# Four token-mixing layers: K, V and R in three fp32r passes, the recurrence's output as one quotient, norms and bounds on ScalarE, and a new order of work

## The diff under test

- K, V and R: inputs and weights are split into a high fp32r half (a copy by ScalarE) and a low one (a subtraction by VectorE), and each product takes three fp32r passes. The products with Wo, Wcr and Wcv stay fp32.
- Both norms' scaling of rows goes from VectorE (`normalise`) to ScalarE, with a shift that GpSimd works out; the two opening norms of the first layer become one, with the second variance worked out from the first.
- The bounds of the exponents go from VectorE to ScalarE as Relu with a bias. The output is one quotient with weights exp(TOP - relu(...)) in place of the blend by tanh.
- The steps are laid out anew: the narrow product runs three steps behind, the wide one and the second norm two, R and the output product one. x has six slots. Each use of a PSUM pair waits by name for its last reader (`freed`).
- Raw weights are staged in one shared buffer, and split in the first steps of each layer.

The core of the diff (in the PE, ACT and DVE queues the lines of the new version; of the old ones only three pieces of VectorE's queue):

```diff
-SLOTS = 5
+SLOTS = 6
+LEAD = 5
+
+TOP = 40.0
...
+        k_w = halves("k_w", [P, CB, C])
+        v_w = halves("v_w", [P, CB, C])
+        r_w = halves("r_w", [P, CB, C])
+        o_w = sb("o_w", [P, CB, C])
+        ck_w = halves("ck_w", [P, CB, F])
+        cr_w = sb("cr_w", [P, CB, C])
+        cv_w = sb("cv_w", [P, FB, C])
+
+
+        w_raw = sb("w_raw", [P, CB * F])
+        raw_k, raw_v, raw_r, raw_o = [w_raw[:, a * CB * C:(a + 1) * CB * C] for a in range(4)]
+        raw_ck, raw_cr = w_raw[:], w_raw[:, 0:CB * C]
...
+            for s in range(LEAD):
+                step(s, True, 0, s)
+            with engine.Fori(LEAD, SEQS - 2) as i:
                 step(i, True)
             step(SEQS - 2, False)
             step(SEQS - 1, False)
             with engine.Fori(1, LAYERS - 1) as l:
+                for s in range(LEAD):
+                    step(SEQS * l + s, False, l, s)
+                with engine.Fori(LEAD, SEQS) as s:
                     step(SEQS * l + s, False)
+            for s in range(LEAD):
+                step(STEPS - SEQS + s, False, LAYERS - 1, s)
+            with engine.Fori(STEPS - SEQS + LEAD, STEPS - 2) as i:
                 step(i, False)
+            for i in range(STEPS - 2, STEPS + LEAD - 2):
...
+            def step(i, first, l=0, s=None):
+                n = i - 3
+                if inside(n):
+                    pe.wait_ge(squared0, n + 1)
+                    pe.wait_ge(squared1, n + 1)
+                    pe.wait_ge(squared2, n + 1)
+                    pe.wait_ge(squared3, n + 1)
+                    freed(pe, (relu3, n), (gated2, n - 1))
+                    pe.wait_ge(cv_w_loaded, 16 * (n // SEQS) + 16)
+                    token_major(pairs[2], kf, cv_w, FB, (0,))
+                    token_major(pairs[2], kf, cv_w, FB, (1,))
+                n = i - 2
+                if inside(n):
+                    pe.wait_ge(xn2, n + 1)
+                    freed(pe, (y_ready, n + 1), (relu2, n - 1), (th_ready, n), (h2_ready, n - 1))
+                    transposes(pairs[1], xd2).then_inc(tr2, 1)
+                n = i - 3
+                if inside(n):
+                    token_major(pairs[2], kf, cv_w, FB, (2,))
+                    token_major(pairs[2], kf, cv_w, FB, (3,)).then_inc(cv_done, 1)
+                n = i - 1
+                if inside(n):
+                    pe.wait_ge(r_lo, n + 1)
+                    freed(pe, (h2_ready, n - 1), (y_ready, n), (relu2, n - 2), (th_ready, n - 1))
+                    pe.wait_ge(r_w_split, n // SEQS + 1)
+                    channel_major_split(pairs[1], r_w, r_x, (0, 1)).then_inc(r_done, 1)
+                n = i - 2
+                if inside(n):
+                    pe.wait_ge(k2_lo, n + 1)
+                    freed(pe, (th2_ready, n - 1), (h1_ready, n + 1), (relu0, n - 1))
+                    pe.wait_ge(ck_w_split, n // SEQS + 1)
+                    channel_major_split(pairs[0], ck_w, xk2, (0, 1)).then_inc(ck_done0, 1)
+                    freed(pe, (v_copied, n + 1), (x_mid, n), (relu1, n - 1))
+                    channel_major_split(pairs[3], ck_w, xk2, (2, 3)).then_inc(ck_done1, 1)
+                n = i
+                if inside(n):
+                    pe.wait_ge(xn1, n + 1)
+                    freed(pe, (relu0, n - 2), (th2_ready, n - 3), (h1_ready, n - 1))
+                    transposes(pairs[0], xd1).then_inc(tr1, 1)
+                n = i - 2
+                if inside(n):
+                    freed(pe, (th_ready, n + 1), (h2_ready, n), (y_ready, n + 1), (relu2, n - 1))
+                    channel_major_split(pairs[1], ck_w, xk2, (4, 5)).then_inc(ck_done2, 1)
+                    freed(pe, (gated2, n - 1), (relu3, n - 1))
+                    channel_major_split(pairs[2], ck_w, xk2, (6, 7)).then_inc(ck_done3, 1)
+                    pe.wait_ge(r2_mixed, n + 1)
+                    freed(pe, (h1_ready, n + 2), (relu0, n), (th2_ready, n - 1))
+                    pe.wait_ge(cr_w_loaded, 16 * (n // SEQS) + 16)
+                    token_major(pairs[0], xd2, cr_w, CB, range(TT)).then_inc(cr_done, 1)
+                n = i - 1
+                if inside(n):
+                    pe.wait_ge(rw_ready, n + 1)
+                    freed(pe, (relu1, n - 1), (v_copied, n), (x_mid, n - 1))
+                    pe.wait_ge(o_w_loaded, 16 * (n // SEQS) + 16)
+                    token_major(pairs[3], rw, o_w, CB, range(TT)).then_inc(wo_done, 1)
+                n = i
+                if inside(n):
+                    pe.wait_ge(k_lo, n + 1)
+                    freed(pe, (relu2, n - 2), (th_ready, n - 1), (h2_ready, n - 2), (y_ready, n - 1))
+                    pe.wait_ge(k_w_split, n // SEQS + 1)
+                    channel_major_split(pairs[1], k_w, k_x, (0, 1)).then_inc(k_done, 1)
+                    pe.wait_ge(v_lo, n + 1)
+                    freed(pe, (x_mid, n - 1), (relu1, n - 2), (v_copied, n - 1))
+                    pe.wait_ge(v_w_split, n // SEQS + 1)
+                    channel_major_split(pairs[3], v_w, v_x, (0, 1)).then_inc(v_done, 1)
 
...
+            def weights_high(w, raw, loaded, high, used, l):
+                act.wait_ge(loaded, 16 * l + 16)
                 if later(l):
+                    act.wait_ge(used, SEQS * l)
+                act.activation(flat(w[0]), raw, ACT.Identity).then_inc(high, 1)
...
+            def step(i, first, l=0, s=None):
+                n = i - 3
+                if inside(n):
+                    act.wait_ge(cr_done, n + 1)
+                    if later(n):
+                        act.wait_ge(x_done, n)
+                    act.activation(th2[:], flat(pairs[0]), ACT.Tanh, scale=0.5).then_inc(th2_ready, 1)
+                n = i - 2
+                if inside(n):
+                    if later(n):
+                        act.wait_ge(cr_done, n)
+                    held_act(2, scale2, n + 1)
+                    rows = flat(xd2).rearrange("p (t c) -> p t c", t=TT)
+                    for t in range(TT):
+                        last = act.activation(rows[:, t, :], slot(n)[:, t, :], ACT.Identity,
+                                              bias=shift2[:, t:t + 1], scale=rstd2[:, t:t + 1])
+                    last.then_inc(xn2, 1)
+                n = i - 1
+                if inside(n):
+                    act.wait_ge(y_ready, n + 1)
+                    if later(n):
+                        act.wait_ge(bb_ready, n)
+                    for cb in range(CB):
+                        last = act.activation(e2b[:, cb, :], y[:, cb, :], ACT.Relu, bias=col(DECAY, n, cb), scale=-1.0)
+                    last.then_inc(fall_arg, 1)
+                if s == 1:
+                    weights_high(r_w, raw_r, r_w_loaded, r_w_high, r_done, l)
...
+                    act.wait_ge(fall_arg, n + 1)
+                    act.activation(e2b[:], e2b[:], ACT.Exp, scale=-1.0).then_inc(e2b_ready, 1)
...
+                    act.wait_ge(k2_mixed, n + 1)
+                    if later(n):
+                        act.wait_ge(ck_done3, n)
+                    act.activation(xk2[0][:], raw_a[:], ACT.Identity).then_inc(k2_hi, 1)
...
+                    act.wait_ge(rise_arg, n + 1)
+                    act.activation(e1b[:], e1b[:], ACT.Exp, scale=-1.0).then_inc(e1b_ready, 1)
+                    for cb in range(CB):
+                        last = act.activation(y[:, cb, :], y[:, cb, :], ACT.Relu, bias=col(FIRST, n, cb), scale=-1.0)
+                    last.then_inc(first_arg, 1)
+                    act.wait_ge(first_arg, n + 1)
+                    act.activation(y[:], y[:], ACT.Exp, bias=top[:], scale=-1.0).then_inc(first_ready, 1)
+                n = i
+                if inside(n):
+                    if later(n):
+                        act.wait_ge(r_mixed, n)
+                    held_act(1, scale1, n + 1)
+                    rows = flat(xd1).rearrange("p (t c) -> p t c", t=TT)
+                    for t in range(TT):
+                        last = act.activation(rows[:, t, :], slot(n)[:, t, :], ACT.Identity,
+                                              bias=shift1[:, t:t + 1], scale=rstd1[:, t:t + 1])
+                    last.then_inc(xn1, 1)
+                n = i - 2
+                if inside(n):
+                    act.wait_ge(ck_done0, n + 1)
+                    if later(n):
+                        act.wait_ge(cv_done, n)
+                    act.activation(wide(0), flat(pairs[0]), ACT.Relu).then_inc(relu0, 1)
+                n = i - 1
+                if inside(n):
+                    act.wait_ge(r_done, n + 1)
+                    if later(n):
+                        act.wait_ge(gated, n)
+                    act.activation(th[:], pairs[1][:], ACT.Tanh, scale=0.5).then_inc(th_ready, 1)
...
+                    act.wait_ge(tr1, n + 1)
+                    for cb in range(CB):
+                        last = act.activation(h1[:, cb, 1:], pairs[0][:, cb, :], ACT.Identity,
+                                              bias=col(LN1B, n, cb), scale=col(LN1W, n, cb))
```

(187 more changed lines are left out.)

712 lines of the change are left out of this document (307 added, 405 removed).

## The computation

```python
x = layernorm(x, ln0_w, ln0_b)                  # x: (16, 512, 256), normalised once before
for l in range(4):
    h = layernorm(x, ln1_w[l], ln1_b[l]); hh = time_shift(h)
    xk, xv, xr = (h * m[l] + hh * (1 - m[l]) for m in (tmk, tmv, tmr))
    k, v = xk @ Wk[l].T, xv @ Wv[l].T
    sr = sigmoid(xr @ Wr[l].T)
    x = x + (sr * wkv(time_decay[l], time_first[l], k, v)) @ Wo[l].T
    h = layernorm(x, ln2_w[l], ln2_b[l]); hh = time_shift(h)
    xk, xr = h * cmk[l] + hh * (1 - cmk[l]), h * cmr[l] + hh * (1 - cmr[l])
    kf = square(relu(xk @ Wck[l].T))            # 256 -> 1024
    x = x + sigmoid(xr @ Wcr[l].T) * (kf @ Wcv[l].T)

def wkv(w, u, k, v):                            # w = -exp(time_decay); per channel, over time
    ww = u + kk; qq = maximum(pp, ww); e1 = exp(pp - qq); e2 = exp(ww - qq)
    out = (e1 * aa + e2 * vv) / (e1 * bb + e2)
    ww2 = pp + w; qq2 = maximum(ww2, kk); e1b = exp(ww2 - qq2); e2b = exp(kk - qq2)
    aa, bb, pp = e1b * aa + e2b * vv, e1b * bb + e2b, qq2
```

## The kernel as it stood

| | us | share |
|---|---|---|
| median of three runs | 3347.53 | |
| the profiled execution | 3346.58 | |
| its span | 3344.8 | |
| TensorE matmul (PE) busy | 3131.8 | 94% |
| TensorE weight load (PEld) busy | 2371.3 | 71% |
| VectorE (DVE) busy | 2848.7 | 85% |
| ScalarE (ACT) busy | 1618.7 | 48% |
| GpSimd (POOL) busy | 175.5 | 5% |

### Its profile

How to read it: one execution, slowest core, us unless ns; L and a number is a source line. 1 busy time by engine, 2 the same in 40 slices (tenths; PEclk the granted TensorE clock), 3 DMA queues, 4 the chain that set the end, 5 groups by cost and what they waited for, 6 DMA issues and landing times. The chain is left out here.

```text
span 3344.8 us, 45764 instructions
## 1 busy us (share of the span) xinstructions
PE 3131.8 (94%) x16384; PEld 2371.3 (71%) x16384; DVE 2848.7 (85%) x5091; ACT 1618.7 (48%) x1846; POOL 175.5 (5%) x119
## 2 busy tenths in 40 slices
PE   2899999999999999999999999999999999968779
PEld 1676777777777777777777777777777777746456
DVE  7999999998888898889888888898888888645556
ACT  1444534444555545554545555455554445434254
POOL 1001001000000000000000000000000000000000
PEclk8999999999999999999999999999999999989899
DMA  2000000001100000001000000011000000043544
GB/s 77 7 19 25 25 13 25 25 19 44 42 25 25 25 25 25 25 28 63 19 19 25 25 25 25 25 53 38 25 25 25 19 19 19 19 143 121 183 135 138
DMA packets 116098, 141.30 MB, mean 42 GB/s; under 512 B 4400, under 2 KB 111280, under 8 KB 112944
## 3 DMA queue, kind: packets, MB, share of 16 engines
q1 hardware_dynamic: 116016, 140.14, 12.8%
HBM read 89.80 MB, written 50.33 MB: 42 GB/s over the span
## 5 line engine op out<-in xcount | busy, mean ns | idle before, releaser
L283 PE MATMUL pair<-wcv_w,kf 128*128 128x256 f32 x4096 | 905.1, 379 | 3.7 <-ACT kf L382 3.7
L283 PEld LDWEIGHTS pair<-wcv_w,kf 128*128 128x128 f32 x4096 | 773.2, 190 | 133.4 <-issue 34.1
L275 PE MATMUL pair<-xk_hi,wck_w_hi 128*128 128x512 f32 x1024 | 411.5, 402 | 5.3 <-DVE xk_lo L598 5.3
L275 PE MATMUL pair<-xk_hi,wck_w_lo 128*128 128x512 f32 x1024 | 399.4, 390 | 0.0
L275 PE MATMUL pair<-xk_lo,wck_w_hi 128*128 128x512 f32 x1024 | 399.4, 390 | 0.0
L283 PE MATMUL pair<-wo_w,rw 128*128 128x256 f32 x1024 | 259.3, 411 | 64.7 <-DVE rw L641 64.7
L371 ACT ACTIVATE h<-pair,par 128x512 f32<-128x512 f32 x256 | 185.1, 774 | 265.2 <-PE pair L293 259.7
L415 ACT ACTIVATE th<-pair 128x1024 f32<-128x1024 f32 x64 | 65.5, 1023 | 499.7 <-PE pair L266 499.7
L398 ACT ACTIVATE v_sb<-pair 128x1024 f32<-128x1024 f32 x64 | 65.5, 1023 | 471.7 <-PE pair L266 471.7
L283 PEld LDWEIGHTS pair<-wo_w,rw 128*128 128x128 f32 x1024 | 211.7, 208 | 105.9 <-issue 71.1
L382 ACT ACTIVATE kf<-kf 128x1024 f32<-128x1024 f32 x256 | 271.1, 1059 | 8.1
(11 more groups left out here) (104 smaller groups left out, 4831.5 us busy)
## 6 DMA issues: line engine op xcount, KB each, us to landing
x_mem<-x SPq DMA_DIRECT2D x64, 512.0 KB, 2.9
x<-x_mem SPq DMA_DIRECT2D x48, 512.0 KB, 3.9
ring<-w_in SPq DMA_DIRECT2D x16, 1024.0 KB, 4.9
x<-x_in SPq DMA_DIRECT2D x16, 512.0 KB, 3.9
xa<-x_mem SPq DMA_DIRECT2D x16, 512.0 KB, 4.0
inner<-x_in SPq DMA_DIRECT2D x16, 512.0 KB, 5.5
x_mem<-xa SPq DMA_DIRECT2D x16, 512.0 KB, 6.2
ring<-x_mem SPq DMA_DIRECT2D x16, 512.0 KB, 4.2
```

Source lines behind the costliest of these rows:

```text
L275: last = pe.matmul(pair[:, j, :], w[a][:, cb, m * P:(m + 1) * P], inp[b][:, cb, :], start=cb == 0 and a + b == 0, stop=cb == CB - 1 and (a ...
L283: last = pe.matmul(pair[:, t // 2, (t % 2) * C:(t % 2 + 1) * C], inp[:, b, t * P:(t + 1) * P], w[:, b, :], start=b == 0, stop=b == nb - 1)
```

## Timing with the edit

New time over old: 0.9594, so faster.

The kernel after the change took 3211.12 us (median of 4 runs, 3209.33 to 3212.66), the kernel before 3346.97 us: a ratio of 0.9594, 95% interval 0.9577 to 0.9610.

The account below looks back on a forecast made before the run. It took TensorE as the limit in the layers, waiting for VectorE in the first. From 3347.5 us: -129 products, -40 first-layer waits, -10 start, +38 hand-offs, +15 layers' edges = 3222 us, range 3165 to 3300.

Parts of the forecast that it names:

- The cheaper products: K, V and R in every step: 12 fp32r passes each instead of fp32, saving 2.0 us a step, 129 us over 64 steps.
- The first layer: First layer: TensorE waits for VectorE, which loses one of two opening norms; most of 43 us goes, 40 in the sum.
- the prediction's rival: Every step: ScalarE and VectorE hand-offs hold TensorE 4 us or more, 256 us over 64 steps; about 3440 us, slower 0.07.
- The loss by hand-offs in every step: TensorE's products wait for results ScalarE hands over, with about one operation of slack: 0.6 us a step lost, 38 us.
- What moved: Work per step: VectorE about 4 us less, ScalarE some 12 us more, from 22.7 to 35 of 41.7 us.
- Layers' edges and the deeper pipeline: At the layers' edges: splitting weights and a deeper pipeline cost 15 us.
- The start: Start of the kernel: shortens by some 10 us.
- The forecast of slower: Whole kernel: in-order queue over 80% busy and hand-offs hold TensorE 4 us or more a step; about 3440 us, chance 0.07.

## Review

### Why the prediction held, and which of its steps failed

**The main cause.** The change made the kernel 4.1% faster mainly because K, V and R take cheaper passes on a TensorE that almost never waits in the last three layers: a step there takes 41.63 us from K to K instead of 43.67. With the three products as fp32 again and everything else new, the kernel took 3296.7 us instead of 3211.1 and such a step 43.69 us: 86 us of the gain are the passes. Of the other 51 us, 41 lie in the first 15 steps, where VectorE was the limit and its work fell from 47.3 to some 40.5 us a step. The passes alone don't do it: with the split put into the old kernel and its old order it took 3435.6 us instead of 3348.2, with VectorE at 42.1 us of work a step and waits of its own besides. In the kernel after VectorE has 36.6 us; with the norms and two bounds put back on VectorE, 41.0 us of work, the kernel took 3327.1 us. These runs show that the passes pay with less work on VectorE and in the new order; which part of that the order does, and whether a better order would do without the move, they don't show. The new form of the output (one quotient) and the sixth slot weren't taken back by themselves.

**The cheaper products: right in kind and in size, but not in all steps.** The prediction took 2.0 us off each of the 64 steps, 129 us. Where nothing waits the passes are worth 2.06 us a step (43.69 with fp32 products, 41.63 with the split). In the first layer they were worth nothing: the first 15 steps took 687.2 us with the split and 678.3 us with fp32 products. Over the whole kernel the passes brought 86 us. The 2.0 us were read from 48 passes of the wide product as 0.231 us each; 0.19 us of these 11.08 us is the early start of the first pass, and the passes go at 0.227.

**The first layer: failed.** There TensorE waits for VectorE, and the prediction said that most of these waits, 40 us, would go along with one opening norm. With the 2.0 us of the products and less its 0.6 us a step for hand-offs, that made about 61 us for the first 15 steps; 32.5 came (719.7 to 687.2). VectorE's work did fall, by 6.8 us a step. But a new wait came: ScalarE's queue held the opening norm's scaling, which waits for GpSimd, ahead of an exponential that VectorE needs, and VectorE stood 4.5 us a step for it. With this scaling moved further back in ScalarE's queue the kernel took 3139.3 us, 72 us less, and the first layer ran at the pace of the others, 41.6 us a step instead of 46.2. So the prediction's rival, a hold by the order of hand-offs for 4 us or more a step, did happen, in one layer of four.

**The loss by hand-offs in every step: failed.** The prediction set aside 0.6 us a step, 38 us, because ScalarE was to be busy 35 of 41.7 us and each hand-off had about one operation of slack. ScalarE came to 33.2 us of 41.9, and away from the layers' edges the steps of the last three layers lose nothing: each takes 41.63 us, and TensorE waits for nothing in them.

**What moved.** VectorE's work was to fall by about 4 us a step; it fell by 2.1 (38.7 to 36.6 in the last three layers). A part of the miss is that the normalising operations were priced by their mean duration, 0.409 us, though they overlap: 112 of them take 38.3 us together, 0.34 us each. With TensorE as the limit this changed no term of the sum.

**Layers' edges and the deeper pipeline: partly there.** 15 us were charged. In the 48 steps from the sixteenth K to the last the kernel after loses 11.2 us at the layers' edges where the kernel before lost 1.7: 9.5 us more. The end gave 7.4 back: from the last K to the experts it took 92.0 us instead of 99.4. **The start:** 7.8 us gained, 10 forecast.

**The sum.** Forecast 3222, measured 3211. The first 15 steps brought 28 us less than forecast, and the 0.6 us a step for hand-offs, 29 us over the other 48 steps, was not lost there. These two misses cancelled, and that is luck; the forecast's closeness shows less than it seems.

**The forecast of slower** (3440 us, if queues and hand-offs hold TensorE in all 64 steps) didn't come for this kernel. The split in the old order took 3435.6 us, but for another reason: VectorE's 42.1 us of work a step and its own waits make a step of 44.7 us, with ScalarE busy 57% of the time.

### What to carry to other kernels

Cheaper work on the busiest engine pays only if the next engine has less to do than the new, shorter step: add up its operations a step first, with those that the cheaper form brings with it. Fitting in isn't enough by itself: 41.0 us of VectorE's work, with the norms and bounds put back, didn't go into a step of 41.6 but made one of 43.1. When an engine's queue is laid out anew, look at every operation that is there in one stage only: what it waits for holds all that stands behind it in that queue, needed or not. And price a wait on the engine that sets the step, not on the one that shows it: here TensorE's named wait was 2.4 us a step, VectorE's was 4.5, and 4.6 came off.

### What the runs showed of the hardware

- A slower clock cost nothing where another engine set the step. In the first layer of the kernel after, TensorE stood 2.46 us for the wide product's input, and in some steps the passes behind it were 0.43 us apart at a granted clock of 0.50, the lower level of 1.2 GHz, before they went on at 0.23. The Trainium skill (TensorE: Matmul & The Clock Gate, What's actually happening) says that the clock falls to 1.2 GHz after idling and returns to 2.4 GHz once the engine is busy; the trace agrees. Steps with and without such a stretch took the same 46.2 us, since TensorE then waited less later in the step, for the input of the output product.
- Turning from an fp32 product to an fp32r one costs next to nothing, though the records look otherwise. The first pass is 0.42 us ahead of the second instead of 0.23, but the fp32 product before it seems 0.19 us shorter (3.26 instead of 3.45 us). Output and K together take 6.21 us in the kernel after (1852.20 to 1858.41), where 3.45 and 12 passes of 0.227 would make 6.17.
- On VectorE 96% busy didn't hold TensorE (first layer with the late scaling), while at 94% it did (norms and bounds back). The share alone doesn't tell. What VectorE does and waits for together tells more: 40.5 us of work and 0.6 of waits in a step of 41.6 in the first case, 41.0 and 1.7 in one of 43.1 in the second.
